# A fused Flamingo layer on one core: the ScalarE exponentials of one pair regrouped around step 1 and step 2

**Profiler page.** The page is one execution under the profiler, slowest core; times in us unless marked ns, Lnnn a source line. Parts: engine busy times, 40 slices in busy tenths (PEclk is TensorE's granted clock), DMA queues, the critical chain, the costliest instruction groups (busy, mean ns, idle before and its releaser), DMA issues.

```text
span 1271.8 us, 33066 instructions
## 1 busy us (share of the span) xinstructions
PE 1109.5 (87%) x12496; PEld 813.8 (64%) x12496; DVE 1020.1 (80%) x1986; ACT 819.9 (64%) x1816; POOL 363.9 (29%) x263
## 2 busy tenths in 40 slices
PE   2148999999999999999999999999999999989997
PEld 1036766666676666667666666766666676666764
DVE  4596978889797888979888897988889797877854
ACT  2648576666757666676766667576666757667442
POOL 3143322312333241233324123332312332230300
PEclk9999999999999999999999999999999999999999
DMA  7912030301203030020303012030301203020000
GB/s 256 271 45 96 19 134 18 117 33 32 100 16 132 16 116 33 29 104 16 132 16 116 33 31 101 16 132 16 116 33 35 97 16 132 0 84 18 1 18 17
DMA packets 42773, 87.41 MB, mean 69 GB/s; under 512 B 6256, under 2 KB 15088, under 8 KB 42096
## 3 DMA queue, kind: packets, MB, share of 16 engines
q1 hardware_dynamic: 42736, 86.91, 20.0%
HBM read 78.25 MB, written 8.65 MB: 68 GB/s over the span
## 4 chain that ended last, share of the span: by engine, by line
ACT 29%; DVE 29%; PE 16%; issue 15%; DMA 8%; POOL 1%; SPq 1%; DVEq 1%; ACTq 0%; POOLq 0%
ACT decay L463 10%; PE hid L857 7%; ACT hid L421 6%; DMA decay<-mscr 5%; PE y L857 5%; ACT gv_h L443 4%; DVE hid L585 4%; DVE hid L583 4%; DVE gv_l L590 2%; ACT C_h L474 2%; DMA mscr<-MT 2%; DVE Ct L602 2%; DVE x L644 2%; DVE uc L640 2%; DVE st L629 2%
## 5 line engine op out<-in xcount | busy, mean ns | idle before, releaser
L857 PE MATMUL hid<-xT_h,w_h 128*128 128x256 f16 x1024 | 279.8, 273 | 18.4 <-ACT hid L421 16.7
L857 PE MATMUL hid<-xT_h,w_l 128*128 128x256 f16 x1024 | 279.5, 273 | 0.0
L857 PE MATMUL hid<-xT_l,w_h 128*128 128x256 f16 x1024 | 279.5, 273 | 0.0
L421 ACT ACTIVATE hid<-hid,b1s 128x256 f32<-128x256 f32 x512 | 207.5, 475 | 69.6 <-PE hid L857 43.7
L857 PE MATMUL y<-w_h,gv_l 128*128 128x512 f16 x512 | 194.6, 380 | 0.0
L857 PE MATMUL y<-w_l,gv_h 128*128 128x512 f16 x512 | 194.0, 379 | 0.0
L857 PE MATMUL y<-w_h,gv_h 128*128 128x512 f16 x512 | 194.0, 379 | 0.0
L857 PE MATMUL u_lora<-a,gv_h 128*128 128x128 f16 x1024 | 163.6, 220 | 34.8 <-DVE gv_l L587 21.5
L441 ACT ACTIVATE gv_h<-hid 128x512 f16<-128x512 f32 x128 | 80.3, 627 | 169.0 <-DVE hid L583 168.9
L463 ACT ACTIVATE decay<-decay,acol 128x128 f32<-128x128 f32 x512 | 154.6, 387 | 26.4 <-DMA decay<-mscr 26.1
L857 PE MATMUL u_lora<-a,gv_l 128*128 128x64 f16 x1024 | 161.1, 193 | 0.0
(11 more groups left out here) (187 smaller groups left out, 2632.6 us busy)
## 6 DMA issues: line engine op xcount, KB each, us to landing
decay<-mscr SPq DMA_DIRECT2D x64, 512.0 KB, 5.6
xin<-in_x SPq DMA_DIRECT2D x16, 512.0 KB, 3.4
kin<-in_ctx_T SPq DMA_DIRECT2D x16, 512.0 KB, 8.6
vin<-in_ctx_tok SPq DMA_DIRECT2D x16, 512.0 KB, 3.5
xres<-in_x SPq DMA_DIRECT2D x16, 512.0 KB, 7.9
out<-xoo SPq DMA_DIRECT2D x16, 512.0 KB, 2.8
hid<-in_w1t SPq DMA_DIRECT2D x2, 1024.0 KB, 5.8
xoo<-in_w2t SPq DMA_DIRECT2D x2, 1024.0 KB, 6.5
```

The costliest lines, as they stand in the source:

```text
L421: act.activation(hid[:, int(second), i % 2, k * T:(k + 1) * T], H[i % 2][:, k * T:(k + 1) * T], ACT.Gelu_apprx_tanh, bias=b1s[:, 2 * i + k ...
L857: return pe.matmul(out_, l, r, start=start, stop=stop, skip_group_check=True)
```

**Starting point.**

- time, median of 3 runs: 1274.66 us (1274.41 to 1276.4)
- the profiled execution: 1273.5 us, its span 1271.8 us
- TensorE (PE) busy: 1109.5 us, 87%
- VectorE (DVE) busy: 1020.1 us, 80%
- ScalarE (ACT) busy: 819.9 us, 64%
- GpSimd (POOL) busy: 363.9 us, 29%
- chain of waits by engine: ACT 29%, DVE 29%, PE 16%, issue 15%, DMA 8%

**Task.**

```python
D = jnp.exp(log_D - max_log_D)                 # the decays: 16 heads, 128 x 128 each
C = qk * D
normalizer = jnp.maximum(jnp.abs(C.sum(-1, keepdims=True)), jnp.exp(-max_log_D))
h = jnp.einsum('bhst,bhtd->bhsd', C / (normalizer + EPS), vh)
...
h = gelu(base1 + z1 @ B1_rf * SCALING)         # once for each of the two experts
y = h @ W2.T + b2 + z2 @ B2_rf * SCALING
res = res + w_topk[:, k:k + 1] * y
...
x = x + jnp.tanh(g_xattn[0]) * _L0_xattn_ref(_layernorm(x), ctx_2048, ctx_2048, ...)
x = x + jnp.tanh(g_ffn[0]) * _L0_ffn_ref(_layernorm(x), ...)
```

**Modification.**

`decays` takes, for each quarter, the heads to do, and signals the quarter when head 7 is done. Of the third quarter (number 2), five exponentials now stand in step 1 ahead of the copy of `z2s`, and three behind it, ahead of the two casts of step 0 (`hi(t, 0)`). In step 2 the table of Exp is named where the third quarter stood, so that it is loaded ahead of the casts of step 1 (`hi(t, 1)`), and the fourth quarter stays behind them.

```diff
             def decays(m, js):
-                for j in js:
+                for j, hs in js:
                     act.wait_ge(m_bc[j].sem, m_bc[j].at(m, 16))
                     if j == 0:
                         act.wait_ge(mx_d.sem, mx_d.at(m, 4))
-                    for h in range(8):
+                    for h in hs:
                         d = unit(j)[:, h, :]
                         last = act.activation(d, d, ACT.Exp, bias=acol[:, 8 * j + h:8 * j + h + 1], scale=-1.0)
-                    last.then_inc(dec_a.sem, 1)
+                    if h == 7:
+                        last.then_inc(dec_a.sem, 1)
...
-                            decays(m, (0, 1))
+                            decays(m, ((0, range(8)), (1, range(8))))
...
                     if i == 1 and ok(t):
                         gelu(t, 1, False)
+                    if i == 1 and ok(m):
+                        decays(m, ((2, range(0, 5)),))
                     if i == 1 and ok(u_):
                         act.wait_ge(z2_p.sem, z2_p.at(u_, 1))
                         act.activation(z2s[:, :, :].rearrange("p a b -> p (a b)"),
...
+                    if i == 1 and ok(m):
+                        decays(m, ((2, range(5, 8)),))
                     if i == 2 and ok(m):
-                        decays(m, (2,))
+                        act.preload_act_table_set("natural_log_exp_and_others")
                     if i >= 1 and ok(t):
                         hi(t, i - 1)
                     if i == 2 and ok(m):
-                        decays(m, (3,))
+                        decays(m, ((3, range(8)),))
```

**Forecast.** ScalarE was taken to carry the chain of waits in steps 1 and 2, with VectorE's slack deciding what remains: 0.15 us saved per pair, 2.4 us over 16 pairs, gives 1272.3 us, range 1264 to 1281 us.

**After the run.** Slower: a run takes 0.84% more time than it did.

The changed kernel takes 1287.45 us (median of 4 runs, 1286.56 to 1289.64) against 1275.53 us for the kernel before (1274.41 to 1276.6). The ratio is estimated at 1.0084, 95% interval 1.0067 to 1.0102 (the two medians alone give 1.0093): slower, by 11.9 us in the medians. The prediction was 1272.3 us with a range up to 1281 us.

The account below looks back on a forecast made before the run.

Parts of the forecast that it names:

- the load and five exponentials fit into ScalarE's idle time of 2.70 us: ScalarE ahead of the z2s copy: a 1.28 us table load and five 0.31 us Exps, 2.81 us, nearly free.
- the casts of step 0 come 1.0 us late, the collision with GpSimd's mask adds 0.45 us, and 1.45 of VectorE's 1.6 us of slack are used: VectorE, steps 0 and 1: 1.45 us delay against 1.6 us slack; fourth quarter starts about 0.15 us earlier per pair.
- the gain holds for all 16 pairs: Whole kernel: about 0.15 us saved per pair, over 16 pairs 2.4 us, giving 1272.3 us.
- TensorE's delay was priced only as lost slack: TensorE ahead of step 4: 1.5 us hold against 1.1 to 1.3 us of waiting; 0.4 us per pair remains, 1281 us.

**Why the prediction was wrong.**

**Main cause.** Most of the loss is TensorE's clock. In step 2 of each turn TensorE stood idle for 0.87 us, waiting for VectorE's rest of the step 0 cast, and for 0.75 us, waiting for VectorE's sum that frees y. In or right behind the second gap the granted clock went to half (0.50) in 7 of the 13 turns behind the first, TensorE was then busy about 1.65 us longer, and ScalarE waited some 1.4 us for the next `hid` (10.0 us in all), which it did in no other turn. The slow turns were 1.49 us longer than the others, 10.4 us in all. With those gaps mostly filled by repeated matmuls (the first gone, the second 0.35 us) and nothing else changed, the clock stayed at 1.00 in all turns and the time fell from 1287.45 to 1275.96 us. Against the kernel before, measured beside each, the loss fell from 11.9 to 1.4 us.

**Step: the load and five exponentials fit into ScalarE's idle time of 2.70 us.** Right. The copy behind them started with no gap, and the load took 1.28 us, as in the kernel before. The Trainium skill ("ScalarE activation tables: per-element evaluation and per-set limits", section "What a function is on this engine") gives one table load, 1283 ns, between functions of two sets; this trace agrees, with 1283 ns in all 16 loads at the line that names the Exp table. By that figure the two extra loads of a turn are, as an estimate, 2.57 us of ScalarE. They did not set the time: with all of them in place the kernel took 1271.07 us once GpSimd's mask of the third quarter was held back, and 1271.4 us once three of the exponentials stood in step 2 again.

**Step: the casts of step 0 come 1.0 us late, the collision with GpSimd's mask adds 0.45 us, and 1.45 of VectorE's 1.6 us of slack are used.** Right in kind and nearly in size. The collision costs 0.56 us (1.25 against 0.69 us for the rest, and 0.69 us once the mask was held back). What remained was forecast as a gain of 0.15 us per pair. With the gaps filled, the 13 turns behind the first took 74.07 us against 74.22 us, but that the two agree is partly luck. In step 2 itself the fourth quarter of the exponentials started 16.19 us behind the `zs` copy in place of 16.24 us, only 0.05 us earlier. The 0.15 us come from the first six of these turns (74.04 against 74.36 us); in the last seven both kernels took 74.09 us. Without the collision the forecast was 0.55 us per pair (1.6 less 1.0 us of slack would be 0.6 us); with the mask held back a turn gained 0.45 us (73.77 us), and the fourth quarter started 0.61 us earlier. On the collision the Trainium skill ("SBUF — State Buffer", section "Who interferes with whom") says that a VectorE instruction with two SBUF inputs contends with a GpSimd instruction that reads SBUF. The trace agrees: this subtraction has two such inputs, and it took 1.25 us where the mask ran beside it and 0.69 us where it didn't.

**Step: the gain holds for all 16 pairs.** Wrong for the first. In the turn of the first pair there is no earlier pair whose z2s copy ScalarE would wait for, so there is no idle time there, and the load and eight exponentials push the casts back in full. That turn took 79.65 us instead of 76.09 us; with the old order put back in it alone, it took 76.25 us. About 2.5 us of the difference come behind the `zs` copy and belong to the order; the other 0.9 to 1.0 us were lost ahead of it, where TensorE's first `hid` matmuls took 0.42 us for some 2 us longer than before, and why they did isn't shown. So even with the clock kept up, the gain of about 2 us was eaten by the 2.5 us.

**Step that failed: TensorE's delay was priced only as lost slack.** The prediction saw that TensorE would be held 1.5 us in step 2, set that against 1.1 to 1.3 us of later waiting, and priced what was left at 0.4 us per pair, 1281 us. Two things were off. At full clock the delay was absorbed: the turns took 74.07 us with the gaps filled, and 74.27 us where the changed kernel kept its clock, against 74.22 us before. But TensorE stood idle while it was held, and what that does to its clock was put at nothing. It made 7 of the turns 1.49 us longer, 10.4 us in all, so the result fell outside the range. The Trainium skill ("TensorE: Matmul & The Clock Gate", section "Part 1: The HAM clock gate (the "warmup" mystery)") says that activity releases the engine's throttle, and that its clock is at one of two levels, 1.2 and 2.4 GHz. The trace agrees: the granted clock was 1.00 ahead of the gaps, 0.50 behind them, and 1.00 again after some 3 us of dense matmuls.

**What tipped it.** The collision with the mask did: with only the mask held back, the three exponentials still stood ahead of the casts, the first gap was 0.31 us, the clock stayed up in all 13 turns behind the first and the kernel took 1271.07 us. With the three exponentials put back into step 2, the first gap was gone, the second was 0.25 us as in the kernel before, and it took 1271.4 us. Both times are about 0.3% below the kernel before. The second edit took the collision away too, so only one half is shown: late casts without the mask kept the clock, and what the mask would do beside casts that are not late isn't shown by any run.

**Open.** Why the clock falls in one turn and holds in the next, with the same gaps, isn't shown by any run here. With the first turn 3.4 us shorter, other turns fell, 8 of them in place of 7.

**What to carry to other kernels.**

When a change makes TensorE wait in the middle of dense work, ask not only whether the wait is made up later but also whether the clock holds: look for a granted clock under 1.00 right behind the gap, and for equal matmuls with two durations. To tell whether such a gap is the cause, fill it with repeated, harmless matmuls and change nothing else. Before multiplying a gain by the number of turns, check the first and the last turn for the idle time that the gain relies on.

**What the runs showed of the hardware.**

- Two gaps of 0.87 and 0.75 us, with 0.5 us of small matmuls between them and small matmuls ahead of them, went with a fall of the clock from 1.00 to 0.50 for about 3 us in 7 of 13 turns. Gaps of 0.31 and 0.75 us did not, in any of 13.
- A single gap of 1.68 us was followed by a fall in the first turn of the kernel with three exponentials back in step 2; one of 1.76 us, in the first turn of the changed kernel, was not.
- At the half clock the 128x512 matmuls of this kernel took 0.61 to 0.63 us in place of 0.38 us, and the 128x256 ones 0.42 us in place of 0.27 us.
- VectorE's subtraction of 128x512 with both inputs in SBUF took 1.25 us beside GpSimd's mask and 0.69 us without it.
- Added work made the kernel faster: 48 more matmuls in a turn saved 11.5 us in all (10.5 us when each kernel is set against the kernel before in the runs beside it).
